# Final biases of the feed-forward part added by VectorE in a graph layer's tail, and the last half group cut to 245 nodes

## Chip, cores and metric

One core of one Trainium2 chip runs the whole program. The metric is the device time of one execution in microseconds (us), as the median of several runs.

## What is computed

A graph layer over 3125 nodes with 256 channels and 50000 edges. Cut to what matters here:

```
xn = layernorm(x)
x  = x + gnn(xn, src, dst, ...) + mix(xn)        # message passing with gates; linear attention
z  = layernorm(x)
shared = relu(relu(z@sW1 + sb1)@sW2 + sb2)@sW3 + sb3
expert_e = relu(relu(z@eW1[e] + eb1[e])@eW2[e] + eb2[e])@eW3[e] + eb3[e]     # 4 experts, 256->128->64->256
gates = softmax(z@gW + gb); top 2; w = softmax of the two values (0 for the others)
out = x + shared + sum over e of w[e] * expert_e
```

The last biases are `sb3`, added with weight 1, and the four rows `eb3[e]`, added with the weight that each node gives to expert e. Everything is float32.

## The kernel before

Every node is a row; 3125 rows are padded to 25 tiles of 128, and 5 tiles make a group of 640 nodes (GN), in two halves of 320 (HN). There are five groups (NG). The program has three stages: up to about 600 us edges are sorted and rows multiplied while the dense work of the attention part runs between; up to about 1117 us rows are gathered and summed for each target; then comes the tail, which the change is about.

**The tail** takes the groups g = 0 to 4 one after another. Each engine has its own program, in order, with semaphores between. PSUM's eight banks are handed out in turn: TensorE's `job()` waits until the bank that is next has been freed, and a reader frees it. VectorE and ScalarE count the same turns and pass by those that are not theirs (`skip`, `pass_by`).

TensorE's order in a group (L1326 to L1374): five pairs of transposes that turn the graph part's result to rows (L1328); the eight gate products of the next group (`gates(g + 1)`, L1315 to L1320, recorded in the helper `product` at L1040); transposes of the normalized rows (helper at L1049); the expert logits (L1337); four products of the shared first layer and eight of the experts' first layer (L1040), two for the shared second layer (L1040), four for the experts' second layer (L1352); three banks of transposes of WGX, the expert weights spread over the channels (L1049); two banks of transposes of `t_w5`, which holds per node the four expert weights and a one (L1361). Then come the outputs of the five tiles. All five banks are taken first (`outs = [job() ...]`), then five products with W3s open them (L1367), and after `taken(w_done)`, which waits until VectorE and ScalarE have read the transposed weights, three more products a tile close them: two with W3e (L1372, L1373) and one that multiplies the five transposed weights of each node (WGT) with the five bias rows (B3, L1374). A float32 product of one pair is two recorded matmuls; a product of a half group over two chunks of channels is four of 320 columns.

VectorE's order in a group: sum of rows and statistics (L1869 to L1878), the gate sums of the next group (L1859), normalized rows (L1885), logits, softmax and top 2 in some twenty small steps (L1892 to L1917), the spreading of the weights to WGX (L1920; it waits for the last product of the experts' first layer, as WGX lies over XT1), the second `mix` of the next group (L1851, L1852), the multiplication of the experts' hidden values E2 by the transposed weights (L1930 twice, L1932), and five additions of a bank to the rows X1 of this group (L1937), whose result SyncE stores. ScalarE evicts and applies relu (L960 to L1008), and copies the transposed `t_w5` to WGT (L1014). GpSimd takes the power of the variance (L750, L755) and the difference of h (L753).

**Loads.** SyncE loads the last weights behind the first stage (L569 to L573): seven DMAs on the semaphore `s_w3`, among them `eb3` as four rows and `sb3` as one. TensorE waits for all of them once ahead of the tail (L1312).

Of the kernel before, what the change touches and what calls it, by code (L numbers as in the profile page):

```python
# [33 lines left out]
X_BY_ACT = 2  # L34
GATE_ORDER = (2, 0, 3, 1)
PART_BANKS = 6
RANK_PER_ENTRY, DENSE_FROM, DENSE_TO = 2, 4, 122
# [95 lines left out]
def gps_layer(nc, x, src, dst, ew_in, ew_out, gamma, beta, W_in, b_in, W_out, b_out, W_x2i, b_x2i,  # L133
# [7 lines left out]
    with ctx:  # L141
# [96 lines left out]
        W3e = cut(DEN, 4096, 2, C)  # L238
        B3 = DEN[:, 4608:4864]
        Wp = cut(Wps, 0, KC, C)  # L240
# [17 lines left out]
        S2 = R4F[:, 0:GN]  # L258
        WGT = R4F[:, GN:2 * GN]
        XL = cut(XLT, 0, GB, C)  # L260
# [189 lines left out]
        def _(sp):  # L450
# [117 lines left out]
            for t, v in ((W1s, sW1.rearrange("(k p) n -> p k n", p=P)),  # L568
                         (W2s, sW2.rearrange("(k p) n -> p k n", p=P)), (W3s, sW3), (B3[0:NEXP, :], eb3),  # L569
                         (B3[NEXP:NEXP + 1, :], sb3.rearrange("(a n) -> a n", a=1)),  # L570
                         (W3e[:, 0, :], eW3[0:2].rearrange("e g o -> (e g) o")),
                         (W3e[:, 1, :], eW3[2:4].rearrange("e g o -> (e g) o"))):
                sp.dma_start(t, v).then_inc(s_w3, 16)  # L573
# [184 lines left out]
        def _(act):  # L758
# [192 lines left out]
            def filled():  # L951
                b = turn_no[0] % 8
                turn_no[0] += 1
                full[b].want(act)
                return b, bank[b]
# [34 lines left out]
            for g in range(NG):  # L990
# [20 lines left out]
                pass_by(3)  # L1011
                for lo, hi in ((0, GN - P), (GN - P, GN)):
                    b, ps = filled()
                    act.activation(WGT[0:NEXP + 1, lo:hi], ps[0:NEXP + 1, 0:hi - lo], ACT.Copy).then_inc(free[b], 1)  # L1014
                pass_by(GB)

        @block.tensor
        def _(pe):
# [292 lines left out]
            pe.wait_ge(s_b2a, ENT)  # L1311
            pe.wait_ge(s_w3, 16 * 7)  # L1312
            pe.wait_ge(s_w4, 16 * 3)
            jobs[0], state["low"], state["n"] = 0, 0, 8

            def gates(g):
                for q in range(8):
                    m, h = GATE_ORDER[q // 2], q % 2
                    seg = slice(g * GN + h * HN, g * GN + (h + 1) * HN)
                    product(HN, [(WC[0][:, k, m * P:(m + 1) * P], AIN[:, k, seg]) for k in range(KC)])  # L1320

            gates(0)
            for g in range(NG):
# [11 lines left out]
                for j in range(GB):  # L1335
                    for k in range(KC):
                        last = mm(ps[:, j * NEXP:(j + 1) * NEXP], XT1[:, k, j * P:(j + 1) * P], Wgate[:, k, :],  # L1337
                                  start=k == 0, stop=k == KC - 1)
                last.then_inc(full[b], 1)
                s1_done = [product(HN, [(W1s[:, k, (q // 2) * P:(q // 2 + 1) * P], XT1[:, k, (q % 2) * HN:(q % 2 + 1) * HN])  # L1340
                                        for k in range(KC)]) for q in range(4)]
                e1_done = [product(HN, [(W1e[:, k, q // 2, :], XT1[:, k, (q % 2) * HN:(q % 2 + 1) * HN]) for k in range(KC)])
                           for q in range(8)]
                taken(s1_done)
                s2_done = [product(HN, [(W2s[:, k, :], S1[:, k, h * HN:(h + 1) * HN]) for k in range(2)]) for h in range(2)]
                taken(e1_done)
                e2_done = []
                for q in range(4):
                    m, h = divmod(q, 2)
                    b, ps = job()  # L1350
                    for e in range(2):
                        last = mm(ps[e * EH2:(e + 1) * EH2, 0:HN], W2e[:, 2 * m + e, :],  # L1352
                                  E1[:, 2 * m + e, h * HN:(h + 1) * HN], start=True, stop=True)
                    last.then_inc(full[b], 1)
                    e2_done.append((b, free[b].n))
                pe.wait_ge(s_wg, g + 1)
                w_done = [transposes(lambda j: WGX[:, j].rearrange("p m c -> p (m c)"), which) for which in range(3)]
                for js in (range(GB - 1), range(GB - 1, GB)):
                    b, ps = job()
                    for n, j in enumerate(js):  # L1360
                        last = pe.transpose(ps[0:NEXP + 1, n * P:(n + 1) * P], t_w5[:, j, :], ident[:, :])  # L1361
                    last.then_inc(full[b], 1)
                    w_done.append((b, free[b].n))
                taken(s2_done)
# [5 lines left out]
                for j, (b, ps) in enumerate(outs):  # L1370
                    n = slice(j * P, (j + 1) * P)
                    mm(ps[:, 0:C], E2[:, 0, n], W3e[:, 0, :], start=False, stop=False)  # L1372
                    mm(ps[:, 0:C], E2[:, 1, n], W3e[:, 1, :], start=False, stop=False)  # L1373
                    mm(ps[:, 0:C], WGT[0:NEXP + 1, n], B3[0:NEXP + 1, :], start=False, stop=True).then_inc(full[b], 1)  # L1374

        @block.vector
        def _(dve):
# [9 lines left out]
            def skip(n=1):  # L1387
                for _ in range(n):
                    full[state["low"] + jobs[0] % state["n"]].n += 1
                    jobs[0] += 1  # L1390
# [472 lines left out]
            for g in range(NG):  # L1863
# [59 lines left out]
                if more:  # L1923
                    mix(g + 1, range(1, KC))
                skip(6)
                for n in range(4):
                    landed((jobs[0] - 1 - n) % 8)
                for k in range(KC):
# [4 lines left out]
                                ps[:, 0:KC * P].rearrange("p (k n) -> p k n", k=KC), ALU.mult).then_inc(free[b], 1)  # L1933
                skip(2)
                for j in range(GB):
# [28 lines left out]
```

## Time and profile before

| | us |
|---|---|
| runs shown, median (lowest to highest) | 1382.42 (1379.93 to 1386.3) |
| the profiled execution | 1379.16 |
| its span, first to last instruction | 1377.4 |
| TensorE busy in the span | 1196.2 (87%) |
| VectorE busy | 649.6 (47%) |
| ScalarE busy | 559.9 (41%) |
| GpSimd busy | 856.4 (62%) |

The profiled execution is 1.76 us longer than its span and lies 3.3 us under the median of the runs. "Granted clock" is the share of full speed that TensorE was given, where 1.0 is 2.4 GHz and 0.5 is 1.2 GHz.

### The profile page before, as it was taken

What the parts mean: (1) busy time and instruction counts of PE and PEld (TensorE: products, weight loads), DVE (VectorE), ACT (ScalarE), POOL (GpSimd) and SP (SyncE); (2) the same over time, 40 slices, a digit from 0 to 9 for tenths busy, and PEclk for the clock granted to TensorE, in tenths of its full rate; (3) what the DMA queues carried; (4) which work ended last, traced back from release to release, by engine and by line L of the source; (5) the groups of instructions that cost most, each with busy time, mean ns of one, the idle gap of its engine ahead of it and who ended that gap; (6) DMA issues with size and microseconds to landing.
All of it is one profiled execution on the core that took longest, in us unless ns stands there. A gap on an engine that the chain in (4) does not pass through costs nothing.

```text
span 1377.4 us, 28010 instructions
## 1 busy us (share of the span) xinstructions
PE 1196.2 (87%) x7147; PEld 987.1 (72%) x7147; DVE 649.6 (47%) x1472; ACT 559.9 (41%) x1467; POOL 856.4 (62%) x870
## 2 busy tenths in 40 slices
PE   2487888779898999978798899999999998999977
PEld 1355566567666676768798899999998776666655
DVE  5984235541343222264454455555544445544522
ACT  6343332332223334344454445465555643224312
POOL 4677777777777777777777777677777741101100
PEclk9999899889999999989999999999999999999989
DMA  5566666788887888577777788878864430100100
GB/s 150 170 210 208 205 209 229 228 286 257 305 308 240 268 280 279 184 253 245 245 240 221 240 256 267 247 254 266 264 206 124 134 93 20 39 20 20 39 20 17
DMA packets 121796, 266.52 MB, mean 193 GB/s; under 512 B 22563, under 2 KB 47017, under 8 KB 121641
## 3 DMA queue, kind: packets, MB, share of 16 engines
q1 hardware_dynamic: 82696, 160.40, 37.1%
q0 software_dynamic: 37632, 103.01, 22.5%
q8 instruction: 65, 1.06, 0.3%
q10 hardware_dynamic: 1312, 1.31, 0.3%
q14 instruction: 91, 0.74, 0.2%
HBM read 199.64 MB, written 65.01 MB: 192 GB/s over the span
## 4 chain that ended last, share of the span: by engine, by line
PE 34%; POOL 24%; issue 19%; DMA 11%; DVE 4%; ACT 3%; POOLq 3%; ACTq 2%; SPq 1%; DVEq 0%
POOL XROW L738 14%; PE low_banks L1264 9%; POOL rows_by_source L726 9%; PE bank L1040 7%; DMA XROW<-xn_rows,source_rows 5%; PE low_banks L1040 4%; DMA rows_by_source<-rings,places_by_source 4%; PE low_banks L1300 3%; PE low_banks L1291 3%; ACT rings L930 2%; POOLq L712 2%; PE bank L1219 1%; ACTq L440 1%; DMA rings<-edges_by_target 1%; DVE AGG_in L1444 1%
## 5 line engine op out<-in xcount | busy, mean ns | idle before, releaser
L738 POOL DMA_INDIRECT XROW<-xn_rows,source_rows x392 | 406.0, 1036 | 132.2 <-issue 103.8
L726 POOL DMA_INDIRECT rows_by_source<-rings,places_by_source x392 | 401.7, 1025 | 131.3 <-issue 112.1
L1264 PE MATMUL low_banks<-XROW,rings 128*128 x984 | 269.2, 421 | 59.8 <-ACT rings L908 31.1
L930 ACT ACTIVATE rings<-XROW,small 128x256 f32 x492 | 209.7, 496 | 243.9 <-POOLq L742 184.1
L1291 PE MATMUL low_banks<-rings 128*128 128x128 f32 x1968 | 245.7, 279 | 42.5 <-ACT rings L930 34.1
L1291 PEld LDWEIGHTS low_banks<-rings 128*128 128x128 f32 x1968 | 234.7, 194 | 53.4 <-issue 39.8
L906 ACT ACTIVATE rings<-low_banks x123 | 125.6, 1021 | 346.0 <-PE low_banks L1264 243.0
L1264 PEld LDWEIGHTS low_banks<-XROW,rings 128*128 128x128 f32 x984 | 192.5, 206 | 90.1 <-issue 64.3
L1300 PE MATMUL low_banks<-rings 128*128 128x128 f32 x1968 | 236.5, 276 | 0.0
L1300 PEld LDWEIGHTS low_banks<-rings 128*128 128x128 f32 x1968 | 229.2, 193 | 0.0
L1542 DVE SCALAR_TENSOR_TENSOR rings<-rings,target_no 128x512 f32<-128x512 f32 x123 | 92.2, 750 | 176.3 <-PE low_banks L1264 167.8
L1781 DVE TENSOR_TENSOR rings<-ramp,small 128x512 f32<-128x512 f32 x123 | 84.5, 687 | 63.8 <-ACT small L936 63.8
L1816 DVE TENSOR_TENSOR AGG_in<-AGG_in,low_banks 128x256 f32 x123 | 51.8, 422 | 114.2 <-PE low_banks L1291 113.8
L1774 DVE TENSOR_TENSOR rings<-ramp,small 128x512 f32<-128x512 f32 x123 | 85.0, 691 | 7.1 <-ACT small L921 6.3
L1825 DVE TENSOR_TENSOR AGG_out<-AGG_out,low_banks 128x256 f32 x123 | 51.8, 421 | 73.7 <-PE low_banks L1300 67.4
L750 POOL TENSOR_TENSOR small<-small 128x5 f32<-128x5 f32 x4 | 4.7, 1177 | 111.5 <-DVE small L1878 111.5
L1040 PE MATMUL bank<-XH,dense 128*128 128x320 f32 x240 | 72.9, 438 | 0.0
L1040 PEld LDWEIGHTS bank<-XH,dense 128*128 128x128 f32 x240 | 46.6, 194 | 15.1 <-issue 0.8
L1094 PEld LDWEIGHTS low_banks<-zero_bf 1*128 1x128 bf16 x246 | 13.8, 93 | 51.4 <-issue 44.2
L753 POOL TENSOR_TENSOR XH<-XH,rings 128x640 f32<-128x640 f32 x10 | 15.2, 1541 | 44.0 <-ACT rings L986 44.0
L936 ACT ACTIVATE small<-rings,entry_off_out 128x4 f32<-128x4 f32 x123 | 33.3, 286 | 11.6 <-DMA rings<-rows_by_source 11.5
L920 ACT ACTIVATE small<-edge_planes,entry_off_in 128x4 f32 x123 | 35.0, 284 | 6.2 <-issue 5.4
(329 smaller groups left out, 1331.6 us busy)
## 6 DMA issues: line engine op xcount, KB each, us to landing
rings<-rows_by_source SPq DMA_DIRECT2D x123, 514.0 KB
rings<-edges_by_target SPq DMA_DIRECT2D x123, 512.0 KB, 5.3
rows_by_source<-rings,places_by_source POOLq DMA_INDIRECT x392, 3.9
XROW<-xn_rows,source_rows POOLq DMA_INDIRECT x392
xn_rows<-XROW SPq DMA_DIRECT2D x5, 640.0 KB, 6.7
x_plus_mix_rows<-AGG_in SPq DMA_DIRECT2D x5, 640.0 KB, 8.7
h_parts_of_gates<-x_again SPq DMA_DIRECT2D x5, 640.0 KB, 5.4
x_again<-h_parts_of_gates SPq DMA_DIRECT2D x5, 640.0 KB
```

The costliest lines, as they stand in the source:

```text
L726: gp.indirect_dma_start(row_dram[:, :], On(ap=ADDR[:, k:k + 1], axis=0), GST[q % 4][:, j, :], None).then_inc(s_sc[q % 4], 16)
L738: gp.indirect_dma_start(GATH[q % 4][:, j, :], None, xn_dram[:, :], On(ap=SRCI[:, k:k + 1], axis=0)).then_inc(s_ga[q % 4], 16)
L906: act.activation(rows[:, :, 1:C], ps[:, :, 1:C], ACT.Copy)
L930: last = act.activation(GW_ROWS[i % 2][:, j, :], GATHF[:, ds(at, C)], ACT.Copy, scale=RELW[:, i % 4, j:j + 1])
L1040: last = mm(ps[0:parts, 0:cols], w, m, start=n == 0, stop=n == len(pairs) - 1)
L1264: last = mm(low[:, ds((slot + (j * C + 1)).with_bounds(min_val=j * C + 1, max_val=1025 + j * C), C - 1)], OHT[i % 2][:, j * P:(j + 1) * P] ...
L1291: last = mm(bank[i % 2][:, k * P:(k + 1) * P], GW_ROWS[i % 2][:, j, k * P:(k + 1) * P], OHW[i % 2][:, j, :], start=j == 0, stop=j == QC - 1)
L1300: last = mm(bank[2 + c % 2][:, k * P:(k + 1) * P], CROW[c % 4][:, j, k * P:(k + 1) * P], OHC[c % 2][:, j, :], start=j == 0, stop=j == QC - 1)
L1542: v.scalar_tensor_tensor(OHT[i % 2], BC[i % 3][:, 0, :], target_no[:, i:i + 1], BC[i % 3][:, 1, :], ALU.is_equal, ALU.mult).then_inc(s_oht, 1)
L1774: v.tensor_tensor(OHW[i % 2], ramp[:, :].unsqueeze(1).to_broadcast([P, QC, P]), REL[:, i % 4, :].unsqueeze(2).to_broadcast([P, QC, P]), AL ...
L1781: v.tensor_tensor(OHC[i % 2], ramp[:, :].unsqueeze(1).to_broadcast([P, QC, P]), KEYC[:, i % 4, :].unsqueeze(2).to_broadcast([P, QC, P]), A ...
L1816: v.tensor_tensor(o, o, bank[i % 2][:, 0:KC * P].rearrange("p (k n) -> p k n", k=KC), ALU.add).then_inc(s_b2a, 1)
```

## The change

The first halves of the output sums stay as they were. The bias product (L1374), the transposes of `t_w5` (L1361) and their copies (L1014) are gone. Instead the five bias rows are loaded spread over all 128 partitions, in five DMAs of 128 KB (`s_w3` counts ten DMAs instead of seven), into free parts of `dense`, `Wproj` and `KMAX`. VectorE adds them to X1: for each of the five rows, five `scalar_tensor_tensor` of 128x256, X1[j] = B3[e] * t_w5[j, e] + X1[j], and a `drain`. These thirty instructions stand after the second `mix` and ahead of the multiplication of E2 by the transposed weights, in each group. Last, every TensorE product of the second half of group 4 has 245 columns instead of 320. ScalarE and VectorE still read 320 columns of these banks.

```diff
--- before.py
+++ after.py
@@ -33,6 +33,7 @@
 GATE_LOADS, FIRST_LOADS, FIRST_AT = 6, 14, 4
 X_BY_ACT = 2
 GATE_ORDER = (2, 0, 3, 1)
+LAST_HALF = N - (NG - 1) * GN - HN
 PART_BANKS = 6
 RANK_PER_ENTRY, DENSE_FROM, DENSE_TO = 2, 4, 122
 SUM_STEPS = -(-NB // 2)
@@ -236,7 +237,8 @@
         W2s = cut(DEN, 3584, 2, P)
         W3s = DEN[:, 3840:4096]
         W3e = cut(DEN, 4096, 2, C)
-        B3 = DEN[:, 4608:4864]
+
+        B3 = [DEN[:, 4608:4864], DEN[:, 4864:5120], Wps[:, 0:C], Wps[:, C:2 * C], KMAX[:, :]]
         Wp = cut(Wps, 0, KC, C)
 
         WD = [cut(F1, d * 512, KC, C) for d in range(2)]
@@ -256,7 +258,6 @@
         S1 = cut(XFLAT, 2560, 2, GN)
         R4F = R4[:, :, :].rearrange("p w c -> p (w c)")
         S2 = R4F[:, 0:GN]
-        WGT = R4F[:, GN:2 * GN]
         XL = cut(XLT, 0, GB, C)
 
         HPART = cut(XLT, 0, KC, GN)
@@ -566,8 +567,8 @@
             for g in range(n_parts[0], NG):
                 h_store(g)
             for t, v in ((W1s, sW1.rearrange("(k p) n -> p k n", p=P)),
-                         (W2s, sW2.rearrange("(k p) n -> p k n", p=P)), (W3s, sW3), (B3[0:NEXP, :], eb3),
-                         (B3[NEXP:NEXP + 1, :], sb3.rearrange("(a n) -> a n", a=1)),
+                         (W2s, sW2.rearrange("(k p) n -> p k n", p=P)), (W3s, sW3), (B3[NEXP], sb3.partition_broadcast(P)),
+                         *((B3[e], eb3[e].partition_broadcast(P)) for e in range(NEXP)),
                          (W3e[:, 0, :], eW3[0:2].rearrange("e g o -> (e g) o")),
                          (W3e[:, 1, :], eW3[2:4].rearrange("e g o -> (e g) o"))):
                 sp.dma_start(t, v).then_inc(s_w3, 16)
@@ -1009,9 +1010,6 @@
                 for q in range(4):
                     relu(E2, q // 2, q % 2, b2e[:, q // 2:q // 2 + 1])
                 pass_by(3)
-                for lo, hi in ((0, GN - P), (GN - P, GN)):
-                    b, ps = filled()
-                    act.activation(WGT[0:NEXP + 1, lo:hi], ps[0:NEXP + 1, 0:hi - lo], ACT.Copy).then_inc(free[b], 1)
                 pass_by(GB)
 
         @block.tensor
@@ -1309,7 +1307,12 @@
 
 
             pe.wait_ge(s_b2a, ENT)
-            pe.wait_ge(s_w3, 16 * 7)
+            pe.wait_ge(s_w3, 16 * 10)
+
+            def width(g, h):
+
+                return LAST_HALF if (g, h) == (NG - 1, 1) else HN
+
             pe.wait_ge(s_w4, 16 * 3)
             jobs[0], state["low"], state["n"] = 0, 0, 8
 
@@ -1317,7 +1320,8 @@
                 for q in range(8):
                     m, h = GATE_ORDER[q // 2], q % 2
                     seg = slice(g * GN + h * HN, g * GN + (h + 1) * HN)
-                    product(HN, [(WC[0][:, k, m * P:(m + 1) * P], AIN[:, k, seg]) for k in range(KC)])
+                    w = width(g, h)
+                    product(w, [(WC[0][:, k, m * P:(m + 1) * P], AIN[:, k, seg.start:seg.start + w]) for k in range(KC)])
 
             gates(0)
             for g in range(NG):
@@ -1337,30 +1341,25 @@
                         last = mm(ps[:, j * NEXP:(j + 1) * NEXP], XT1[:, k, j * P:(j + 1) * P], Wgate[:, k, :],
                                   start=k == 0, stop=k == KC - 1)
                 last.then_inc(full[b], 1)
-                s1_done = [product(HN, [(W1s[:, k, (q // 2) * P:(q // 2 + 1) * P], XT1[:, k, (q % 2) * HN:(q % 2 + 1) * HN])
-                                        for k in range(KC)]) for q in range(4)]
-                e1_done = [product(HN, [(W1e[:, k, q // 2, :], XT1[:, k, (q % 2) * HN:(q % 2 + 1) * HN]) for k in range(KC)])
+                parts = [slice(h * HN, h * HN + width(g, h)) for h in range(2)]
+                s1_done = [product(width(g, q % 2), [(W1s[:, k, (q // 2) * P:(q // 2 + 1) * P], XT1[:, k, parts[q % 2]])
+                                                     for k in range(KC)]) for q in range(4)]
+                e1_done = [product(width(g, q % 2), [(W1e[:, k, q // 2, :], XT1[:, k, parts[q % 2]]) for k in range(KC)])
                            for q in range(8)]
                 taken(s1_done)
-                s2_done = [product(HN, [(W2s[:, k, :], S1[:, k, h * HN:(h + 1) * HN]) for k in range(2)]) for h in range(2)]
+                s2_done = [product(width(g, h), [(W2s[:, k, :], S1[:, k, parts[h]]) for k in range(2)]) for h in range(2)]
                 taken(e1_done)
                 e2_done = []
                 for q in range(4):
                     m, h = divmod(q, 2)
                     b, ps = job()
                     for e in range(2):
-                        last = mm(ps[e * EH2:(e + 1) * EH2, 0:HN], W2e[:, 2 * m + e, :],
-                                  E1[:, 2 * m + e, h * HN:(h + 1) * HN], start=True, stop=True)
+                        last = mm(ps[e * EH2:(e + 1) * EH2, 0:width(g, h)], W2e[:, 2 * m + e, :],
+                                  E1[:, 2 * m + e, parts[h]], start=True, stop=True)
                     last.then_inc(full[b], 1)
                     e2_done.append((b, free[b].n))
                 pe.wait_ge(s_wg, g + 1)
                 w_done = [transposes(lambda j: WGX[:, j].rearrange("p m c -> p (m c)"), which) for which in range(3)]
-                for js in (range(GB - 1), range(GB - 1, GB)):
-                    b, ps = job()
-                    for n, j in enumerate(js):
-                        last = pe.transpose(ps[0:NEXP + 1, n * P:(n + 1) * P], t_w5[:, j, :], ident[:, :])
-                    last.then_inc(full[b], 1)
-                    w_done.append((b, free[b].n))
                 taken(s2_done)
                 outs = [job() for _ in range(GB)]
                 for j, (b, ps) in enumerate(outs):
@@ -1370,8 +1369,7 @@
                 for j, (b, ps) in enumerate(outs):
                     n = slice(j * P, (j + 1) * P)
                     mm(ps[:, 0:C], E2[:, 0, n], W3e[:, 0, :], start=False, stop=False)
-                    mm(ps[:, 0:C], E2[:, 1, n], W3e[:, 1, :], start=False, stop=False)
-                    mm(ps[:, 0:C], WGT[0:NEXP + 1, n], B3[0:NEXP + 1, :], start=False, stop=True).then_inc(full[b], 1)
+                    mm(ps[:, 0:C], E2[:, 1, n], W3e[:, 1, :], start=False, stop=True).then_inc(full[b], 1)
 
         @block.vector
         def _(dve):
@@ -1922,6 +1920,11 @@
                 last.then_inc(s_wg, 1)
                 if more:
                     mix(g + 1, range(1, KC))
+
+                for e in range(NEXP + 1):
+                    for j in range(GB):
+                        v.scalar_tensor_tensor(X1[:, j, :], B3[e], t_w5[:, j, e:e + 1], X1[:, j, :], ALU.mult, ALU.add)
+                    dve.drain()
                 skip(6)
                 for n in range(4):
                     landed((jobs[0] - 1 - n) % 8)
@@ -1931,7 +1934,6 @@
                 b, ps = next_bank()
                 v.tensor_tensor(E2[:, :, GN - P:GN], E2[:, :, GN - P:GN],
                                 ps[:, 0:KC * P].rearrange("p (k n) -> p k n", k=KC), ALU.mult).then_inc(free[b], 1)
-                skip(2)
                 for j in range(GB):
                     b, ps = next_bank()
                     last = v.tensor_tensor(OUTR[:, j, :], ps[:, 0:C], X1[:, j, :], ALU.add)
```

## Rows read from the trace of the kernel before

**Rows 1.** Busy time by stretch: length, then PE, PEld, DVE, ACT, POOL, clock, DMA, GB/s.
```profile
1190.00:1234.00 44.00, 42.63 (x196) 29.71 (x195) 21.32 (x71) 14.66 (x29) 4.21 (x3) 1.00 0.09 30
```
**Rows 2.** Chain that ended last, end of group 1: start, length (us), engine, line.
```profile
1221.71 1.30 DVE rings L1930 x2
...
1223.15 1.53 PE bank L1367 x6
...
1225.54 0.43 PE bank L1372 x2
...
1226.41 0.62 PE bank L1374 x2
1227.03 0.63 PE bank L1372 x2
...
1233.77 0.59 PE low_banks L1328 x4
```
**Rows 3.** VectorE in order of time, same stretch: start, length.
```profile
1218.51 0.82 DVE L1852 SCALAR_TENSOR_TENSOR rings<-XH,rings 128x640 f32<-128x640 f32 x1
1221.71 1.28 DVE L1930 TENSOR_TENSOR rings<-rings,low_banks 128x512 f32<-128x512 f32 x2 [2.38 <-PE low_banks L1049]
1222.92 0.41 DVE L1932 TENSOR_TENSOR rings<-rings,low_banks 128x256 f32<-128x256 f32 x1
```
**Rows 4.** TensorE in order of time, same stretch.
```profile
1220.92 1.31 PE L1049 MATMUL low_banks<-ident,rings 128*128 128x128 f32 x10
1222.07 0.60 PE L1361 MATMUL low_banks<-ident,small 128*5 128x128 f32 x4
```
**Rows 5.** VectorE in order of time at four places: nearest forms and a drain.
```profile
197.24 0.47 DVE L1633 SCALAR_TENSOR_TENSOR KMAX<-bank,small,KMAX 128x256 f32<-128x256 f32 x1
...
571.31 0.61 DVE L1736 SCALAR_TENSOR_TENSOR AGG_out<-ident,small,AGG_out 128x128 f32<-128x128 f32 x2
...
1192.84 0.41 DVE L1875 BATCH_NORM_STATS2 small<-rings 128x6 f32<-128x256 f32 x1
1193.37 0.17 DVE L1402 TENSOR_TENSOR small<-small 128x5 f32<-128x5 f32 x1
...
1216.64 1.10 DVE L1920 COPY rings<-small 128x256 f32<-128x256 f32 x5 [0.39 <-PE low_banks L1040]
```
**Rows 6.** Busy time by stretch, around a wait of TensorE.
```profile
1140.60:1147.20 6.60, 5.09 (x16) 4.11 (x17) 5.52 (x18) 0.00 (x0) 0.00 (x0) 0.51 0.00 0
```
**Rows 7.** Chain that ended last, from there and from groups at full clock.
```profile
1142.11 1.97 PE low_banks L1328 x8
...
1144.51 4.59 PE bank L1040 x12
...
1240.40 3.23 PE bank L1040 x12
...
1245.72 2.37 PE low_banks L1337 x20
...
1278.71 0.87 PE low_banks L1328 x8
...
1334.34 4.40 PE bank L1337 x20
1338.74 4.85 PE bank L1040 x12
```
**Rows 8.** TensorE in order of time: first and last waits of the tail.
```profile
1142.11 1.97 PE L1328 MATMUL low_banks<-ident,rings 128*128 128x128 f32 x8 [4.10 <-DVE rings L1852]
...
1331.21 2.40 PE L1049 MATMUL low_banks<-ident,rings 128*128 128x128 f32 x10 [7.04 <-DVE rings L1885]
```
**Rows 9.** VectorE in order of time, last group.
```profile
1353.39 1.10 DVE L1920 COPY rings<-small 128x256 f32<-128x256 f32 x5 [0.39 <-PE low_banks L1040]
...
1370.56 0.42 DVE L1937 TENSOR_TENSOR rings<-low_banks,rings 128x256 f32<-128x256 f32 x1 [1.26 <-PE low_banks L1374]
```
**Rows 10.** SyncE in order of time: issues of the last weights.
```profile
584.65 0.45 SPq L573 DMA_DIRECT2D dense<-in_L_ffn_eb  x1
```

## Prediction, made before the changed kernel was run

> **What bounds the kernel now.** I read the busy time by stretch first, then the chain that ended last, then each engine in order of time. In the tail TensorE is busy 42.6 of 44.0 us of a group at full clock, VectorE 21.3 and ScalarE 14.7 [rows 1]. A group begins with L1328, at 1233.8 us and again at 1278.7 us [rows 2, 7], so a period is 44.9 us, and the chain runs through TensorE nearly all of it. VectorE is half idle, which invites moving work to it. But the chain leaves TensorE at one place in a group: it goes through VectorE's L1930, then back to L1367 [rows 2]. So the share of busy time is the wrong guide. What counts is whether VectorE is free just ahead of L1930. Its gap there is 2.38 us long, from the end of `mix` (L1852, 1219.33) to L1930 (1221.71) [rows 3].
>
> **What goes.** The first tile of the outputs takes 1.49 us, from L1372 at 1225.54 to the next at 1227.03, and the other four 1.68 each, since from the second tile on L1372 too lasts 0.63 instead of 0.43 [rows 2]. Without L1374, L1372 and L1373 are two neighbours of like shape, 0.43 each as the first of them, so 0.86 a tile and 4.3 us for five. Now the stretch from 1225.54 to L1328 at 1233.77 is 8.2 us: L1374 costs 3.9 us a group, its own 0.62 a tile and the 0.20 that it adds to the product behind it. The Trainium skill, "TensorE: Matmul & The Clock Gate", section "LDWEIGHTS (loading the stationary operand)", says that loading weights takes time by columns and not by contraction rows; by that alone L1374 would be one more product of 0.43 and its removal worth 2.2 us a group, and the sum below would be some 9 us worse. The chain's own rows decide for 3.9.
>
> The transposes of `t_w5` (0.71 us a group, the first four 0.60) lie beside L1930 already [rows 4, 3]. They open another gain. Today the five banks of the outputs wait until L1930 has freed two of them, and L1367 starts at 1223.15. Two jobs fewer, and the banks belong to the second layers, which ScalarE has read by then; L1367 can start at 1222.07, where L1361 starts now. This is only a gain if nothing else holds the outputs' second half. ScalarE's L1014 is on nobody's path: nothing.
>
> **What comes.** Thirty VectorE instructions a group, in program order between L1852 and L1930. No row has this form. The nearest are the same operation with a pointer scalar: 0.47 us for 256 columns (L1633, one operand in PSUM), and two of 128 columns in SBUF in 0.61 us, of 0.35 each, so 0.26 from start to start (L1736) [rows 5]. The further 128 columns cost 0.47 - 0.35 = 0.13, which gives 0.39 from start to start. A drain ends that overlap (0.09) and adds the gap seen between L1875's end (1193.25) and L1402 (1193.37), 0.12 [rows 5]. The block is 25 x 0.39 + 5 x 0.21 = 10.8 us. From below it is bounded by the cheapest instruction of 256 columns, the copy L1920 at 1.10 / 5 = 0.22, and from above by no overlap at all, 25 x 0.47 + 0.6 = 12.4. I take 10.8, as L1633 and L1736 are the same operation.
>
> **Sum of a group at full clock.** The block starts at 1219.25 (L1852 overlaps it a little) and ends at 1230.05. L1930 and L1932 take 1221.71 to 1223.33, 1.62 us, and end at 1231.7. TensorE picks up 0.14 later, as it does today from 1223.01 to 1223.15, and loses 0.24 in filling (ten matmuls of L1367 need 2.39 us from 1223.15 to 1225.54, where ten in a stream need 2.15). So the 4.3 us of outputs begin at 1232.1, and L1328 at 1236.4 instead of 1233.8: **+2.6 us** [rows 2, 3]. All that L1374 gave back is spent on the wait. VectorE's L1937 keeps up (0.42 a tile against 0.86). The next group's front hangs on L1328 as today, so the delay adds up over groups 0 to 3.
>
> **The clock.** TensorE is done with L1367 at about 1222.1 + 2.15 = 1224.2 and then stands for 7.6 us. The trace has two such waits in the tail, of 4.10 and 7.04 us [rows 8]. After the first the granted clock was 0.51, so the lower level, 1.2 GHz, over 6.6 us [rows 6]; after the second the matmuls took about double as well. What it cost: after the first, L1328 x8 took 1.97 against 0.87 and twelve of L1040 4.59 against 3.23, together **2.46 us**. After the second, L1337 took 4.40 against 2.37, L1040 4.85 against 3.23, 3.65 us, and with the ten transposes 2.40 against 1.31 it is 4.7 us in all [rows 4, 7, 8]. I take 2.46, because work follows the new wait without gaps, as after the first; 4.7 is the upper end and nothing the lower. The same page of the Trainium skill, in Part 1, calls the lower rate the default and activity what lifts it, and the profile's throttled time times a half the price; that would be 3.3 us for the 6.6 us stretch and 4 us more in the sum. It speaks against this change, and so do the two rows.
>
> **Group 4.** The second halves shrink by 75 columns. A matmul of 320 columns takes 0.27 us (3.23 / 12), one of 256 takes 0.215 (half of 0.43) [rows 7, 2], so 75 columns are 0.063 us. Ahead of L1920 lie five such products that matter (two of the shared layer, at half clock, three of the experts' until ScalarE's small exponential), 20 x 0.063 + 0.5 = 1.8 us. L1920 ends at 1354.49 today [rows 9], then at 1352.7. With the block, L1930 and the pickup the outputs start at 1352.6 + 10.8 + 1.62 + 0.14 + 0.24 = 1365.4 and end at 1369.7; the last L1937 starts at 1370.56 today [rows 9], TensorE ending at 1370.5. That is -0.8, with the clock +1.7. The gates of group 4, made in group 3, save 16 x 0.063 = 1.0.
>
> **Loads.** Ten DMAs for seven, three more issues of up to 0.45 us on SyncE at 585 us, and 0.64 MB [rows 10]. They are done 500 us ahead of the tail, and what stands behind them on SyncE, the first loads of the second stage, moves by a microsecond or so beneath a stage that lasts 500 us. I cost it at nothing; uncovered it would be 1.5 us.
>
> **The sum.** 4 x (2.6 + 2.46) + 1.7 - 1.0 = **+20.9 us**. Against the profiled execution, 1379.2, that is 1400.1; it lies 3.3 us under the median of 1382.4, so for the median 1403.3, say 1403. A measurement of this kernel can tell about 0.5%, 7 us, from no change.
>
> **Rivals.**
> *The clock stays up.* All as above without 2.46 a group: 4 x 2.6 - 0.8 - 1.0 = +8.6, 1391. Against it: both waits in rows 8 were followed by the lower level, one of them shorter than the new wait. Chance 0.12.
>
> *The clock stays down longer.* 4.7 a group, as after the second wait: 8.6 + 5 x 4.7 = +32, 1414. For it: waits now come in every group. Against: the outputs and gates behind the wait are dense. Chance 0.1.
>
> *VectorE's block is short enough: faster.* The mechanism is the pace of the additions. At the copy's 0.22 the block is 6.6 us; TensorE waits 3.4 us, under the shortest wait that was seen to cost the clock, and a group gains 4.2 - 2.6 = 1.6. Groups 0 to 3 give -6.4, group 4 -0.8 - 4.2 = -5.0, the gates -1.0: 1370. The point is a pace of 0.32 with the clock up: then 5 x (10.8 - 9.1) makes up the +8.6. For it: the additions read SBUF alone, and the copy shows what one such instruction can take. Against it: L1633 and L1736 do the same two operations with a pointer and are slower. Chance 0.06.
>
> *The narrower half does not do what it says*, since ScalarE and VectorE still read 320 columns and set the pace: the 2.8 us of group 4 and its gates are missing, 1406. It lies in the range and goes with the forecast.
>
> **How the numbers follow.** The forecast and its near kin (1398 to 1408) have 0.72, the other three 0.28. The range from 1388 to 1412 holds the forecast, the full-clock rival and the drain and pace bounds (a block at 12.4 adds 1.6 a group, 8 in all, 1411); beyond it lie most of the long-clock rival and the fast one. Slower by over 0.5% (above 1389.3) is the forecast, the long clock and most of the full-clock case: 0.82. Within 0.5%: 0.11. Faster: 0.07.
>
> **What would show it.** In the changed profile: a group of `scalar_tensor_tensor` x125 of about 0.47 us with B3's tiles; L1930 starting about 1.6 us behind the last of them instead of on L1049, that is, released by VectorE's own order; an idle time of 7 to 8 us before L1372, released by L1932, five times; a clock near 0.5 for some microseconds behind each; L1372 and L1373 at 0.43 at full clock; periods of 50 us instead of 44.9. It would be wrong if the block lasted under 9 us, if the clock stayed at 1.0 through the waits, or if L1372 started before the block's end.

## The result, and the profile after

| | before | changed |
|---|---|---|
| median of the runs (us) | 1383.01 (1379.93 to 1386.3) | 1407.38 (1404.32 to 1418.02) |
| profiled execution, span (us) | 1379.16, 1377.4 | 1404.32, 1402.6 |
| TensorE busy in the span | 1196.2 (87%) | 1184.7 (84%) |
| VectorE busy in the span | 649.6 (47%) | 700.5 (50%) |
| mean granted clock | 0.959 | 0.948 |

The changed kernel takes 1.0183 of the time of the kernel before, interval 1.015 to 1.0217: 24.4 us slower by the medians, 25.2 us by the two spans.

The chain that ended last, in group 1 of the changed kernel (start, length, engine, line), answers to [rows 2]. Lines have moved by a few: L1926 and L1927 are the new additions and their drains, L1933 and L1935 the multiplication of E2, L1371 and L1372 the products with W3e, L1332 the next group's first transposes.

```profile
1206.41 2.37 PE low_banks L1341 x20
1208.78 6.10 PE bank L1038 x16
1214.88 4.31 PE low_banks L1038 x16
...
1226.69 1.58 DVE rings L1926 x4
1228.27 0.08 issue
1228.35 0.48 DVE rings L1926
...
1236.85 0.08 issue
...
1237.12 1.28 DVE rings L1933 x2
...
1238.88 1.19 PE low_banks L1371 x2
1240.08 0.85 PE low_banks L1372 x2
...
1243.49 0.44 PE low_banks L1372 x2
1243.93 0.43 PE bank L1371 x2
...
1245.66 0.44 PE bank L1332 x4
```

VectorE in order of time there (start, length, in brackets the idle time before), which answers to [rows 3]:

```profile
1225.47 0.82 DVE L1850 SCALAR_TENSOR_TENSOR rings<-XH,rings 128x640 f32<-128x640 f32 x1
1226.21 4.21 DVE L1926 SCALAR_TENSOR_TENSOR rings<-dense,small,rings 128x256 f32<-128x256 f32 x10
1230.50 4.21 DVE L1926 SCALAR_TENSOR_TENSOR rings<-Wproj,small,rings 128x256 f32<-128x256 f32 x10
1234.79 2.07 DVE L1926 SCALAR_TENSOR_TENSOR rings<-KMAX,small,rings 128x256 f32<-128x256 f32 x5
1237.12 1.28 DVE L1933 TENSOR_TENSOR rings<-rings,bank 128x512 f32<-128x512 f32 x2 [0.27 <-issue]
```

And TensorE at the same place, then its busy time and granted clock in three stretches: the wait, the outputs behind it, and the shared first layer 30 us earlier (length, PE, PEld, DVE, ACT, POOL, clock, DMA, GB/s).

```profile
1230.32 1.02 PE L1366 MATMUL bank<-dense,edge_planes 128*128 128x256 f32 x4
1238.88 1.19 PE L1371 MATMUL low_banks<-dense,rings 128*128 128x256 f32 x2 [7.54 <-DVE rings L1935]
```
```profile
1209.60:1213.00 3.40, 3.40 (x8) 2.15 (x7) 0.41 (x1) 0.83 (x2) 0.38 (x1) 0.55 0.00 0
1231.20:1238.80 7.60, 0.15 (x1) 0.00 (x0) 7.12 (x17) 0.00 (x0) 0.00 (x0) 0.85 0.00 0
1238.80:1243.80 5.00, 4.92 (x13) 4.00 (x14) 0.85 (x2) 0.00 (x0) 0.00 (x0) 0.54 0.00 0
```

What to see: VectorE goes through 25 additions from 1226.21 to 1236.86, 10.65 us with the four drains between them, without a gap that another engine caused. The E2 multiplication, which used to wait for TensorE's transposes, now waits for its own engine (0.27 us "issue"). TensorE is through with L1366 at 1231.3 and stands for 7.54 us, and when it starts again it has half the clock: 0.85 us for two output matmuls instead of 0.43, until 1243.5. Groups 0 to 3 all have this wait (7.54, 7.54, 7.53, 7.54 us) and group 4 one of 6.44, and all five start again at half the clock.

The first matmul of each group's opening transposes starts at 1142.11, 1189.12, 1233.70, 1278.28 and 1322.86 before, and at 1143.49, 1194.45, 1245.49, 1296.62 and 1344.74 after; the last addition at 1370.56 and 1395.77. So the five groups take 3.9, 6.5, 6.6, 3.5 and 3.3 us more, 23.8 in all, and 1.4 us are there before the tail begins.

### The profile page after: what moved, and what is told of

Read it like the earlier page. It is cut to its first block, busy times and chain, and to the rows that moved or that the text cites. A ratio compares the mean times of both kernels' runs of the same rounds, so it can differ in the third digit from the quotient of the medians.

```text
span 1402.6 us, 27998 instructions
## 1 busy us (share of the span) xinstructions
PE 1184.7 (84%) x7072; PEld 988.9 (71%) x7072; DVE 700.5 (50%) x1597; ACT 556.3 (40%) x1457; POOL 850.8 (61%) x870
## 4 chain that ended last, share of the span: by engine, by line
PE 28%; POOL 25%; issue 20%; DMA 10%; DVE 7%; ACT 4%; POOLq 3%; ACTq 2%; DVEq 1%; SPq 0%
POOL XROW L739 16%; PE low_banks L1262 9%; POOL rows_by_source L727 9%; PE bank L1038 8%; DMA XROW<-xn_rows,source_rows 6%; DMA rows_by_source<-rings,places_by_source 4%; PE low_banks L1038 3%; ACT rings L931 3%; DVE rings L1926 2%; POOLq L713 2%; PE bank L1217 1%; ACTq L441 1%; PE low_banks L1289 1%; DVE AGG_in L1442 1%; DMA dense<-in_dst 1%
## 5 line engine op out<-in xcount | busy, mean ns | idle before, releaser
L1038 PE MATMUL bank<-XH,dense 128*128 128x320 f32 x240 | 71.9, 434 | 0.0
L1038 PEld LDWEIGHTS bank<-XH,dense 128*128 128x128 f32 x240 | 46.0, 192 | 14.6 <-issue 0.2
L1092 PEld LDWEIGHTS low_banks<-zero_bf 1*128 1x128 bf16 x246 | 13.8, 93 | 52.4 <-issue 46.0
```

The costliest lines, as they stand in the source:

```text
L1038: last = mm(ps[0:parts, 0:cols], w, m, start=n == 0, stop=n == len(pairs) - 1)
```

## The experiments

Ratios are to the kernel before on the same chip, with 95% intervals. Edits are to the changed kernel where nothing else is said.

### Without the block (e1_no_block)

```diff
-                for e in range(NEXP + 1):
-                    for j in range(GB):
-                        v.scalar_tensor_tensor(X1[:, j, :], B3[e], t_w5[:, j, e:e + 1], X1[:, j, :], ALU.mult, ALU.add)
-                    dve.drain()
```

> The changed kernel without the 25 additions and 5 drains a group; it leaves out the last biases. Theory (the block's place ahead of the E2 multiplication is the whole loss): TensorE's wait ahead of the outputs' second half disappears and the clock stays up between the groups, so each group gets what the removal of the bias product and of the transposes gave, 3.9 + 1.1 us, and group 4 its narrower halves: 28 us under the kernel before, about 1355. Rival (the spread loads, or something else of the change, costs as well): it ends above 1365. Rival (the block costs only its own wait, not the clock): 1355 too, but then the groups of the changed kernel would show full clock behind the wait.

Measured: 1359.47 us, 0.9815 (0.9781 to 0.9849), that is 25.6 us under the kernel before (by the interval 20.9 to 30.3), with 28 expected. TensorE in order of time at the end of a group:

```profile
1219.95 1.46 PE L1366 MATMUL low_banks<-dense,edge_planes 128*128 128x256 f32 x6
1221.24 1.03 PE L1366 MATMUL bank<-dense,edge_planes 128*128 128x256 f32 x4
1222.11 0.59 PE L1371 MATMUL low_banks<-dense,rings 128*128 128x256 f32 x2
...
1226.42 0.60 PE L1332 MATMUL bank<-ident,rings 128*128 128x128 f32 x4
```

No line has an idle time in brackets, and the five tiles take 4.31 us from L1371 to L1332. Groups 1 and 2 last 41.05 us (L1332 at 1185.37, 1226.42 and 1267.48), 3.5 less than before, though one low-clock stretch at the shared first layer lies in each (L1038 x16 took 6.10 us, as in the changed kernel). So what the removals give agrees with their price within the noise, the three added loads cost nothing that can be seen, and the block costs 1.0183 - 0.9815, some 51 us by the ratios.

### Three rows instead of five (e2_three_rows)

```diff
-                for e in range(NEXP + 1):
+                for e in range(3):
```

> The changed kernel with the block cut to three of the five bias rows (15 additions, 3 drains a group); it leaves out two rows of the last biases. Theory (TensorE waits one for one for what the block is longer than its room): the block is 4.3 us shorter, the wait 3.2 us instead of 7.5, and five groups give 21 us. If the clock holds through a wait of 3.2 us, 12 us more. So 1375 to 1386. Rival (only the presence of a wait there matters, not its length): near 1400.

Measured: 1381.46 us, 0.996 (0.9935 to 0.9985), 31 us under the changed kernel by the ratios. TensorE's wait in group 1 and in group 3, and the clock over wait and outputs of group 1 and over the outputs of group 3:

```profile
1231.17 0.67 PE L1371 MATMUL low_banks<-dense,rings 128*128 128x256 f32 x2 [3.25 <-DVE rings L1935]
1319.26 1.19 PE L1371 MATMUL bank<-dense,rings 128*128 128x256 f32 x2 [3.25 <-DVE rings L1935]
```
```profile
1227.00:1236.00 9.00, 5.75 (x29) 4.76 (x28) 5.62 (x13) 0.00 (x0) 0.00 (x0) 1.00 0.00 0
1319.26:1324.00 4.74, 4.74 (x11) 3.84 (x12) 0.85 (x2) 0.00 (x0) 0.00 (x0) 0.50 0.00 0
```

3.2 us were expected and 3.25 came: 4.29 us less wait for 4.3 us less block, one for one. This wait, shorter than the two of [rows 8], left the clock at 1.00 in groups 0, 1 and 2. In group 3 a wait of the same 3.25 us was followed by a clock of 0.50, and in group 4, behind 2.16 us, the outputs began at full pace and fell to half after some 0.9 us. So a wait of this length can end either way. The step from three rows to five is still steeper than the step up to three, 31 us for two rows against 20 for three by the ratios: the waits explain some 21 of the 31, and the clock, now low behind all five waits instead of behind two, is the likely rest.

### TensorE kept busy in the wait (e3_kept_busy)

```diff
-                for j, (b, ps) in enumerate(outs):
-                    mm(ps[:, 0:C], S2[:, j * P:(j + 1) * P], W3s, start=True, stop=False)
+                for r in range(4):
+                    for j, (b, ps) in enumerate(outs):
+                        mm(ps[:, 0:C], S2[:, j * P:(j + 1) * P], W3s, start=True, stop=r < 3)
```

> The changed kernel, and TensorE repeats the five products that open the outputs three more times (6.5 us of matmuls in its wait of 7.5); same result, same block. Theory A (the clock falls because TensorE stands, and the second stretch of low clock in a group, at the shared first layer, follows from the first): both vanish, about 2.4 us a group and 1.8 in some, 15 to 18 us under the changed kernel, 1390 to 1393. Theory B (the second stretch has a cause of its own): 12 us, 1395, with a low clock left at the logits. Rival (the granted clock is not governed by the wait): no change, 1407.

Measured: 1397.39 us, 1.0083 (1.0044 to 1.0121), so 13.8 us under the changed kernel by the ratios. Wait and outputs of group 1, then the shared first layers of groups 1 to 3:

```profile
1239.92 0.67 PE L1372 MATMUL low_banks<-dense,rings 128*128 128x256 f32 x2 [1.06 <-DVE rings L1936]
```
```profile
1231.00:1244.00 13.00, 11.94 (x56) 10.22 (x55) 9.90 (x24) 0.00 (x0) 0.00 (x0) 1.00 0.01 1
1207.30:1214.10 6.80, 6.80 (x18) 4.99 (x19) 0.53 (x3) 2.14 (x4) 2.06 (x2) 0.51 0.01 2
1258.50:1261.90 3.40, 3.40 (x9) 2.33 (x9) 0.89 (x3) 0.91 (x2) 1.35 (x1) 0.52 0.00 0
1306.30:1309.70 3.40, 3.40 (x8) 2.34 (x9) 0.85 (x3) 0.93 (x2) 1.37 (x1) 0.52 0.00 0
```

Theory B holds. More matmuls, none of them of use, and the kernel gets faster, because the clock stays at 1.00 through wait and outputs: 4.39 us from L1372 to L1332 against 6.61. But the low clock at the shared first layer is still there, in three groups. The long wait is not needed for it: e1_no_block, which has no such wait, has it in three groups too.

Group 2 here lasts 48.82 us (L1332 at 1244.31 and 1293.13), of which the low clock at the shared first layer is some 1.7. Without it that is 47.1, 2.5 us more than the 44.58 of the kernel before: the price of the wait at full clock.

### The block behind the multiplication (e4_behind)

The four lines of the block move from ahead of `skip(6)` to behind the last E2 multiplication, ahead of the five last additions.

> The changed kernel with the whole block of 25 additions moved behind the E2 multiplication, ahead of the five last additions. Theory (place, not amount, decides): the outputs no longer wait for the block, but their banks are freed late, so TensorE now stands 5 to 6 us in the next group's transposes, which need the banks of the first two outputs. A group takes some 0.3 us more than before at full clock, plus 2.5 to 4 for the clock: 1392 to 1400. Rival (amount decides: VectorE is the bound of a group wherever the block stands): 1407 as the changed kernel. Rival (the block is hidden there): 1360.

Measured: 1398.58 us, 1.0102 (1.0056 to 1.0147). The outputs follow L1366 at once, and the wait has moved into the next group's transposes, as their bank is one that a late addition has to free:

```profile
1187.74 0.60 PE L1332 MATMUL bank<-ident,rings 128*128 128x128 f32 x4
1193.42 1.11 PE L1332 MATMUL bank<-ident,rings 128*128 128x128 f32 x4 [5.08 <-DVE rings L1939]
```

The clock was 0.52 behind this wait of 5.08 us. Neither the amount alone nor the one place decides: 10.7 us of additions in one piece stick out at both places that were tried.

### The narrow half alone (e6_narrow_only)

To the kernel before, only the widths of the change:

```diff
-                    product(HN, [(WC[0][:, k, m * P:(m + 1) * P], AIN[:, k, seg]) for k in range(KC)])
+                    w = width(g, h)
+                    product(w, [(WC[0][:, k, m * P:(m + 1) * P], AIN[:, k, seg.start:seg.start + w]) for k in range(KC)])
```

> The kernel before with nothing but the second half of group 4 cut to 245 columns. Theory: 2 to 4 us less, 1380, seen in the profile as 0.87 instead of 1.08 us for four matmuls and 1.0 us less in the gates of group 4. Rival (VectorE and ScalarE, which still read 320 columns, set the pace): no change at all in the last stretch.

Measured: 1384.83 us, 0.9986 (0.995 to 1.0023), inconclusive by the time. In the chain of group 4 sixteen matmuls take 3.81 us (first line) where they took 4.31 in the kernel before (second line):

```profile
1347.73 3.81 PE bank L1041 x16
```
```profile
1347.90 4.31 PE bank L1040 x16
```

Eight of sixteen are narrow, so 0.063 us each, and TensorE does set the pace; the rival falls. But this execution had a low clock at the shared first layer in groups 1, 2 and 3, which the profiled execution of the kernel before had in none. That is the same thing as in e3_kept_busy, here in a kernel with no block at all, and it hides a gain of this size: group 1 lasted 46.26 us and group 2 47.94, where the kernel before had 44.58, so such a stretch cost 1.7 us once and 3.4 the next time.

### The block split (e5_split)

```diff
+                dve.drain()
+                v.tensor_tensor(X1, X1, B3[NEXP].unsqueeze(1).to_broadcast([P, GB, C]), ALU.add)
+                dve.drain()
                 skip(3)
...
-                for e in range(NEXP + 1):
+                for e in range(1):
...
+                for e in range(1, NEXP):
+                    for j in range(GB):
+                        v.scalar_tensor_tensor(X1[:, j, :], B3[e], t_w5[:, j, e:e + 1], X1[:, j, :], ALU.mult, ALU.add)
+                    dve.drain()
                 for j in range(GB):
                     b, ps = next_bank()
```

> The changed kernel with its block split by where VectorE stands anyway: the row of the shared part as one addition of 128x1280 behind the normalized rows, one expert's row where the block stands now, the other three behind the E2 multiplication. Theory (VectorE has the time, only the place was wrong): TensorE's wait ahead of the outputs goes, one of about 1 us comes in the next group's transposes, a group takes 4.2 us less than before, the last 5 with its narrow halves: 22 us under the kernel before, about 1361 to 1365. Rival (the late additions only move the wait to the next group's statistics): 1380 and more.

Measured: 1372.01 us, 0.9901 (0.9866 to 0.9936). The profiled execution took 1366.6 us. The mechanism is as expected: no wait at the outputs, 0.79 us in the transposes, and groups 0 and 1 lasting 41.75 and 40.64 us. By the time it gained 14 us instead of 22. Groups 2 and 3 of its profile had the low clock at the logits and the shared first layer and lasted 44.02 and 43.77 us, over 3 us more than group 1 each. That is most of what is missing, if other executions are like this one. The shared row is not the same work here as in the block: one addition of 128x1280 in 1.49 us, in place of five of 0.48.

### The bias products in a run (e7_bias_run) and early (e8_bias_early)

To the kernel before. In the first, the bias products leave the loop over the tiles and get a loop of their own behind it. In the second, that loop stands ahead of the wait for the E2 multiplication, the transposes of `t_w5` stand ahead of the experts' second layer, and the last half is narrow:

```diff
                 for j, (b, ps) in enumerate(outs):
                     n = slice(j * P, (j + 1) * P)
...
+                for j, (b, ps) in enumerate(outs):
+                    n = slice(j * P, (j + 1) * P)
                     mm(ps[:, 0:C], WGT[0:NEXP + 1, n], B3[0:NEXP + 1, :], start=False, stop=True).then_inc(full[b], 1)
```

> The kernel before, with the bias products of the five tiles in a run of their own behind the ten products with W3e. Same work. Theory (what made the bias product cost 0.82 us a tile was changing between weights of 5 and of 128 rows, and not its columns): 0.39 us a tile comes back except at the ends of the run, 1.3 to 1.6 us a group, 7 us in all, 1378. Rival (the 0.62 us belong to the product itself): no change, and the five products take 0.62 each in the run too.

> The kernel before with the narrow last half, the transposes of the weights moved ahead of the experts' second layer, and the bias products in a run between the opening products and the wait for the E2 multiplication. Theory: the outputs open 1.1 us earlier, the run costs 2.5 instead of 3.9, the transposes now cost their 0.7: 2.0 us a group and 2.8 for the narrow half, 13 us under the kernel before, about 1371. Rival (what is moved ahead only waits for ScalarE's copies there): 1380.

Measured: 1381.76 us, 0.9968 (0.9946 to 0.999), and 1372.54 us, 0.9888 (0.9854 to 0.9923). The chain of the first:

```profile
1229.21 0.43 PE low_banks L1372 x2
1229.64 0.43 PE low_banks L1373 x2
1230.07 1.49 PE bank L1376 x6
1231.56 0.86 PE low_banks L1376 x4
1232.42 0.59 PE low_banks L1328 x4
```

Ten bias matmuls take 2.35 us in a run, 0.43 a pair but for the first, where they had cost 3.9 us a group one by one [rows 2]. The product with five rows is no dearer than one with 128; the change from one to the other was, 0.2 us each way. By the time e7_bias_run gained 4.4 us (1.4 to 7.5) with 7 expected, so its profile carries the finding better than its median.

In e8_bias_early TensorE has no wait left at the outputs: the bias run stands there (L1378), and L1383 follows it at once.

```profile
1229.67 1.02 PE L1378 MATMUL low_banks<-dense,edge_planes 5*128 5x256 f32 x4
1230.62 0.70 PE L1383 MATMUL bank<-dense,rings 128*128 128x256 f32 x2
```

### The logits later (e9_logits_later), and with the split block (e10_split_logits)

TensorE does the first two products of the shared first layer, then the logits, then the other two; the readers of the banks count accordingly.

```diff
+                s1_done = [product(HN, ...) for q in range(2)]
                 b, ps = job()
...
                 last.then_inc(full[b], 1)
-                s1_done = [product(HN, ...) for q in range(4)]
+                s1_done += [product(HN, ...) for q in range(2, 4)]
```

> The kernel before, with the expert logits (a wait of 1.0 us and twenty matmuls of 4 columns) moved behind the first two products of the shared first layer. Theory (the low clock at the shared first layer, seen in this kernel's relatives with and without the block, comes from this thin stretch, in some groups of some executions): the low clock there disappears and with it up to 1.7 us in each group that had it; the median falls by 3 to 7 us, 1378 to 1382, and the spread of the runs shrinks. Rival (the low clock there has another cause): the stretches stay and the time too, or it gets worse, because the logits' chain of small steps starts 2 us later.

> The split block of the run before (shared row early, one row where the block stood, three behind the E2 multiplication) and the later logits together. Theory: the two gains add, no group has a low clock at the shared first layer, 1363 to 1369. Rival (with periods of 40 us the small steps of VectorE become the bound, since they start later): no gain over the split block, 1372, and TensorE waits for the spread weights.

Measured: 1379.09 us, 0.9966 (0.9934 to 0.9998), runs from 1373.18 to 1387.39 against 1376.26 to 1396.7 of the kernel before; and 1359.3 us, **0.9826 (0.979 to 0.9862)**, runs from 1357.63 to 1363.41. The second computes everything and is the fastest complete kernel of this study: 24 us under the kernel before and, by the ratios, 49 under the changed one. Its TensorE in order of time, at the logits and at the group's end:

```profile
1232.61 2.39 PE L1039 MATMUL bank<-rings,dense 128*128 128x320 f32 x8 [1.00 <-ACT rings L963]
1234.84 2.29 PE L1344 MATMUL low_banks<-small,rings 128*128 128x4 f32 x20
1236.99 2.40 PE L1039 MATMUL low_banks<-rings,dense 128*128 128x320 f32 x8
```
```profile
1219.38 0.60 PE L1333 MATMUL bank<-ident,rings 128*128 128x128 f32 x4
1219.81 0.38 PE L1333 MATMUL low_banks<-ident,rings 128*128 128x128 f32 x2
1220.98 0.77 PE L1333 MATMUL low_banks<-ident,rings 128*128 128x128 f32 x4 [0.79 <-DVE rings L1947]
```

Groups 1 and 2 last 40.65 us each (1178.73, 1219.38, 1260.02). The rival, VectorE's small steps as the bound, is not seen. The theory had no low clock left at the shared first layer; the profile has one, in group 3, where eight matmuls behind the logits took 4.09 us against 2.40 above:

```profile
1277.40 4.09 PE L1039 MATMUL bank<-rings,dense 128*128 128x320 f32 x8
```

The logits' move alone is only just clear of no change, so that it works as meant rests more on the counts below than on its time.

## Why the prediction was right, and where it was off

Slower was forecast, by 20.9 us, at 1403; it came at 1407.4, inside the range and above the forecast by 3.5 us of difference.

**The place.** That TensorE would wait for the block ahead of the outputs' second half, released by the E2 multiplication, is in the profile (7.54 us in groups 0 to 3, 7.6 said; 6.44 in group 4), and e1_no_block and e2_three_rows show that the wait follows the block one for one beyond its room. At full clock it costs a group 2.5 us (e3_kept_busy), with 2.6 forecast. The period of 44.9 us that the prediction read is 44.58: its two starts of L1328 are starts of pieces of the chain, and the first transposes start at 1233.70 and 1278.28. The sum does not use it.

**The block's price.** 10.8 us said with its five drains; 10.91 measured from the first addition to the start of L1933 (1226.21 to 1237.12), of which the last 0.26 us are the fifth drain and the step to L1933. An addition takes 0.48 us and starts 0.395 after the last one; a drain adds 0.17 us to that pace instead of 0.21. The rival of a quick block falls with it.

**What the removals gave.** 3.9 + 1.1 us a group and the narrow half make 28 us, and e1_no_block measured 25.6 (20.9 to 30.3). The Trainium skill's rule in "TensorE: Matmul & The Clock Gate", section "LDWEIGHTS (loading the stationary operand)", that a weight load takes its time by columns, agrees with the trace of e7_bias_run: a load of 5 rows took 184 ns in the mean, one of 128 rows 190.

```profile
L1376 PEld LDWEIGHTS bank<-dense,edge_planes 5*128 5x128 f32 x24 | 4.2, 184 | 1.6 <-issue 1.0
L1373 PEld LDWEIGHTS bank<-dense,rings 128*128 128x128 f32 x24 | 4.6, 190 | 0.6
```

The 3.9 us of the chain were right too, for the order of the kernel before; the difference of 0.4 us a tile is the cost of the alternation, which the prediction had taken as the product's own and its neighbour's.

**The clock.** 2.46 us a group said. The outputs take 6.61 us from L1371 to L1332 in the changed kernel and 4.39 in e3_kept_busy, so 2.2. Five groups of that are 11 us; e3_kept_busy gave back 13.8 by the ratios, whose intervals are 5 us wide each way. The rivals of a clock that stays up and of one that stays down for 4.7 us a group both fall.

**What was missing.** The sum had one low-clock stretch a group. The profile has a second in groups 1 and 2, at the shared first layer behind the logits: 6.10 us for sixteen matmuls in group 1 against 4.31, 1.8 us. They are why groups 1 and 2 exceed the 5.06 predicted by 1.4 and 1.5 us; the clock behind the wait, which cost 0.25 less than said, takes the rest back. Group 4 too was under-priced, 3.3 us against 1.7: its slow stretch at the start, which the kernel before also has, was longer. Twelve L1038 took 5.90 us against 4.85 [rows 7], though four of them are narrow:

```profile
1360.71 5.90 PE bank L1038 x12
```

Both come from the front of a group and not from the change: e1_no_block has the first kind in three groups, and in e7_bias_run, with neither block nor narrow half, the twelve of group 4 took about 6 us.

**What cancelled.** Group 0 took 3.9 us more where 5.06 were forecast. Its first wait, of 4.10 us, is in both kernels, but in the changed one the transposes behind it still ran at full pace, eight in 1.15 us against 1.97 [rows 8]:

```profile
1143.49 1.15 PE low_banks L1332 x8
```

Group 3 took 3.5 where 4.1 were forecast, and 1.4 us were there before the tail. So the sum came within 4.3 us of the 25.2 between the two spans with errors of both signs, and that it is so close is in part luck. The 1.4 us are no price of the loads: in the twelve profiles the tail's first transposes start anywhere from 1137.41 (e6_narrow_only) to 1145.33 (e8_bias_early), and in e1_no_block and e2_three_rows, which have the same loads, at 1142.69 and 1142.01.

**The offset of 3.3 us** between the median and the profiled execution of the kernel before stays unexplained. Low-clock stretches like those of e6_narrow_only and e7_bias_run may be part of it, as that execution had none at the shared first layer. In its 54 later runs, on three chips and from 1376 to 1397 us, the ten fastest had a mean granted clock of 0.959 and the ten slowest 0.952. But the scatter ahead of the tail is a candidate too. This is argued, not shown.

**The sum as the runs split it.** Without the block -26 us; the block's wait at full clock +37 (e3_kept_busy against e1_no_block, 1.0083 - 0.9815; the five waits add up to 36.6); the clock +14. Together +25.

## What to carry to other kernels

An engine that is half idle by its busy share can still have no room at the one place where work is put: read what stands right behind that place in program order and who waits for it. Work with slack is best cut up and laid into the engine's existing gaps, some ahead of the urgent step and the rest behind it; the same bias sums cost 51 us in one piece ahead of it and some 12 in three pieces (e5_split against e1_no_block, by the ratios). And a wait of TensorE has two prices, its length and the clock after it, so a wait that shrinks can give back more than the difference, as from 7.5 to 3.25 us in three groups of four.

## What the runs showed of the hardware

- **Waits and the clock.** Behind the waits of 7.54 and 6.44 us (changed kernel), 7.04 (kernel before) and 5.08 (e4_behind) TensorE restarted at about 0.5 of its clock, 1.2 GHz; through waits of 1.06 and 0.79 us it kept 1.0. Between them the length did not decide: a wait of 3.25 us kept 1.0 three times and was followed by 0.50 the fourth time, in one execution, and the wait of 4.10 us was followed by half pace at once in the kernel before and only after eight transposes in the changed one. The rule in Part 1 of the Trainium skill's "TensorE: Matmul & The Clock Gate", that how busy TensorE has been sets its rate, agrees with e3_kept_busy: useless matmuls in the wait kept the clock at 1.00 and made the kernel 14 us faster.
- **A thin stretch was often followed by a low clock as well.** The logits (1.0 us of waiting and twenty matmuls of 4 columns in 2.4 us, counted as busy) were followed by a granted clock of about half at the shared first layer in 27 of 40 groups, counting groups 0 to 3 in one profiled execution of each of ten kernels; the kernel before had none of them in its execution. It cost a group 1.7 us or about twice that (e6_narrow_only). In the two kernels with two wide products ahead of the logits it was 1 of 8. This is a count over different kernels, and one execution each, so that the thin stretch is the cause is likely and not shown, and how much the move gives is open.
- **Alternating weights of 5 and of 128 rows** cost 0.2 us at each change, beside 0.43 us for a product of 256 columns of either kind (the kernel before against e7_bias_run).
